# Storing the neighbour sums of a spiral scan cell by cell, with the eight images side by side

## The chip, the cores and the metric

The kernel runs on all 8 cores of one Trainium2 chip. The cores don't talk to each other: each takes 8 of the 64 images. The time is the device time in microseconds of the slowest core. The kernel before took 903.85 us (median of 3 runs, 900.06 to 904.27).

A core has a matrix engine (TensorE, PE in the profile, its weight loads PEld), VectorE (DVE), ScalarE (ACT), GpSimd (POOL) and SyncE (SP), which here issues DMAs. Each engine works through its own list in order; semaphores tie them together. An array in on-chip memory has 128 partitions, and here the partition is always the channel; what follows is the order of the elements inside one partition.

## The reference

Four layers run one after the other over `x` of shape (64, 32, 32, 128): a spiral scan, two attention layers, another spiral scan. The scans are what the change touches:

```python
g = x.reshape(B, h * w, c)
def step(g, inp):                      # 1024 steps, from the centre of the image outwards in a spiral
    ci, ni, nm, nc = inp               # the cell, its up to 4 neighbours, a mask, their number
    local = g[:, ci, :]
    neigh = (g[:, ni, :] * nm[None, :, None]).sum(axis=1) / nc
    u = jnp.concatenate([local, neigh], axis=-1)
    y_sc = jnp.tanh(u @ w1 + b1) @ w2 + b2
    return g.at[:, ci, :].set(local + y_sc[:, None] * w_y[None, :]), None
```

Each cell needs the old value of itself and of the neighbours that the spiral has not reached, and the new value of those that it has. Between the scans stand two attention layers per image, `softmax(q k^T) v` plus the input over 1024 cells; they are not changed.

## The kernel before

**Levels.** The 1024 dependent steps are sorted into 123 levels of up to 17 cells that don't depend on each other. All 8 images of a core go side by side, so a level is up to 17 x 8 = 136 columns. For each level PE multiplies the tanh of the hidden values with `w2` (`steps`, line 1480, four passes over PE), DVE adds the result to what the next level's hidden values need (`add_terms`, lines 1031 and 1033), ACT takes the tanh (`squash`, line 1284), and PE goes on with the next level. DVE also writes the new cells into `state` (`update`, line 1087). This ring of PE, DVE and ACT runs 123 times in each scan.

**What is prepared ahead.** The part of `u @ w1` that is known early comes as matrix products for a batch of one or two levels: `own_products` with the cells themselves (for most batches from `own_stage`, a copy that ACT packed, line 1451; for the others straight from `state`, line 1437) and `near_products` with the sum of the neighbours known so far, from the buffer `near` (line 1437; for the last side of the spiral `tail_products`, line 1470). `take_products` (ACT line 1259, DVE line 1050) moves them out of PSUM into `ready`, to which `add_terms` adds. PE does the near products of a batch three levels ahead of it (two from level 64 on), in its queue between the `steps` of two levels, and tops up with products of zeros (`idle_products`, line 1487).

**How `near` is made.** It has one sum for each cell and image. Most of it is made by few large additions on blocks of cells, listed once for all by `chunk_sums` and run through `first_sum` (lines 723 and 726):

- at a scan's start DVE and POOL share the cells of the first 10 levels (392 and 80 cell additions; for 5 images and then for 3), then DVE makes the additions of `OUTER_SUMS` (384 cells);
- POOL makes the rest beside the levels: 269, 684, 518 and 245 cell additions for the chunks that begin at levels 10, 26, 50 and 88, spread over slots between batches (`CHUNK_SLOTS`); the first part of a chunk, over old and new cells, is made of the largest pieces;
- neighbours that come into being only during the scan are added by `late_sums` on POOL (line 850, scaling on 857), each after the `updated` semaphore of its level. POOL's list holds them in the same row as the chunk sums, so a late sum can't begin before the chunk sums ahead of it.

A near product waits for the late sums of its batch (`late_summed`), at a chunk's first batch also for `chunk_summed` and `outer_summed`. DVE has the outer sums ahead of its first `add_terms`.

**The layout.** `state` and `near` are both `[P, IMAGES, CELLS]`: a cell and the next one of the same image are neighbours in memory, and the same cell of the next image is 1024 elements (4096 bytes) further on. Large additions (`block_of`) have the images outermost and walk through runs of cells. The products and the late sums (`by_cell`, `both`) walk through the images innermost, so each element is 4096 bytes from the last.

Of the kernel before, what the change touches and what calls it, by code (L numbers as in the profile page):

```python
# [15 lines left out]
P = 128  # L16
SIDE = 32
CELLS = SIDE * SIDE
# [5 lines left out]
IMAGES = BATCH // CORES  # L24
# [505 lines left out]
def stride(first, step, n):  # L530

    end = first + step * (n - 1) + (1 if step > 0 else -1)
    return slice(first, end if end >= 0 else None, step)


def network(nc, ctx, t):

    sb = lambda name, shape, dt=F32: ctx.enter_context(nc.sbuf_tensor(name, shape, dt))
# [8 lines left out]


    state = [sb(f"state{n}", [P, IMAGES, CELLS]) for n in range(2)]
    near = sb("near", [P, IMAGES, CELLS])  # L550

    def image(i, cells):
        return state[1][:, job_image(i), cells]

    def by_cell(buffer, first, step, n):

        return buffer[:, :, stride(first, step, n)].rearrange("p b n -> p n b")

    def both(buffer, first, step, n):

        a = by_cell(buffer, first, step, n)
        return bass.AP(tensor=a.tensor, offset=a.offset, ap=[a.ap[0], [1, 2], *a.ap[1:]])

    def rings(buffer, first, n):

# [142 lines left out]

    def block_of(buffer, images, first, distance, rows, step, n):

        a = buffer[:, images, :]
        return bass.AP(tensor=a.tensor, offset=a.offset + first,
                       ap=[a.ap[0], [CELLS, images.stop - images.start], [distance, rows], [step, n]])
# [989 lines left out]
def build_program(shapes):  # L1703
    nc = bass.Bass("TRN2", target_bir_lowering=False)
    t = {n: nc.dram_tensor(n, shape, F32, kind="ExternalInput").ap() for n, shape in shapes.items()}
    t["y_cells"] = nc.dram_tensor("y_cells", [P, IMAGES * CELLS], F32, kind="ExternalOutput").ap()
    with ExitStack() as ctx:
        network(nc, ctx, t)
    return nc
# [23 lines left out]
```

## Time and profile before

| | |
|---|---|
| median of 3 runs | 903.85 us (900.06 to 904.27) |
| the profiled execution | 902.44 us, span of its slowest core 900.9 us, so 1.5 us lie around the span |
| spans of the 8 cores | 893.3 to 900.9 us |
| PE / PEld busy | 847.6 / 561.1 us (94% / 62%) |
| DVE / ACT / POOL busy | 612.5 / 537.5 / 430.5 us (68% / 60% / 48%) |
| first scan / attention / second scan | to about 262 us / to about 660 us / to the end |

The slowest core is core 4, and all rows are of it. PE is busy in nearly the whole span, but part of that are the products of zeros, and a matmul's end in the trace is modelled, so a busy PE says little. In a scan one has to ask which engine a level waits for.

### The profile page before, as it was taken

The page shows a single profiled execution, that of the slowest core. Times are in us where ns is not written, and L with a number is a line of the kernel's source. Part 1 is how long each engine was busy: PE and PEld are TensorE (multiplying, and loading weights), DVE is VectorE, ACT ScalarE, POOL GpSimd, SP SyncE. Part 2 cuts the span into 40 slices and gives each one's busy share as a digit, 9 for nine tenths or more (in the row PEclk, how much of TensorE's full clock was granted, in tenths as well). Part 3 has the DMA queues.
Part 4 walks back from the last instruction along what each step waited for, and adds up shares of the span by engine and source line. Part 5 has one row for each costly group of instructions (what it writes and reads, how often), then busy time and mean ns, then how long its engine had stood idle before and what let it go on. Part 6 is the DMA issues. An engine that isn't in the chain of part 4 may idle for free.

```text
span 900.9 us, 21003 instructions; the slowest of 8 cores (893.3 to 900.9 us)
## 1 busy us (share of the span) xinstructions
PE 847.6 (94%) x4287; PEld 561.1 (62%) x4333; DVE 612.5 (68%) x2298; ACT 537.5 (60%) x1272; POOL 430.5 (48%) x1142
## 2 busy tenths in 40 slices
PE   2999999999998999999999999999999999999998
PEld 1767787788963444444555555554467777877875
DVE  3877776566757677777777777776376777755563
ACT  4355555334657788878878888887434555543332
POOL 2765554452101555555555555556675655445310
PEclk9999999799999899999999999999999999999999
DMA  7000000000000000000000000000000000001112
GB/s 216 6 1 2 2 3 1 2 1 8 2 19 14 7 14 15 18 11 12 14 12 10 13 14 13 13 15 2 2 2 1 2 1 2 2 13 42 32 48 60
DMA packets 18042, 15.09 MB, mean 17 GB/s; under 512 B 6528, under 2 KB 14720, under 8 KB 17920
## 3 DMA queue, kind: packets, MB, share of 16 engines
q1 hardware_dynamic: 17056, 13.22, 5.6%
q8 instruction: 42, 0.69, 0.3%
q14 instruction: 80, 0.66, 0.3%
q10 hardware_dynamic: 864, 0.53, 0.2%
HBM read 5.22 MB, written 4.33 MB: 11 GB/s over the span
## 4 chain that ended last, share of the span: by engine, by line
PE 73%; POOL 8%; issue 8%; DVE 5%; ACT 3%; DMA 2%; POOLq 0%; SPq 0%; DVEq 0%; ACTq 0%
PE psum L1437 18%; PE psum L1480 13%; PE psum L1601 11%; PE psum L1487 9%; PE psum L1560 4%; PE psum L1624 3%; PE psum L1451 3%; PE psum L1609 2%; PE psum L1607 2%; PE psum L1606 2%; POOL probs_low L883 2%; PE psum L1581 2%; POOL near L726 2%; PE psum L1639 2%; DMA state<-x_cells 1%
## 5 line engine op out<-in xcount | busy, mean ns | idle before, releaser
L1284 ACT ACTIVATE hidden<-pre,reach 128x40 f32<-128x40 f32 (+14 forms) x488 | 144.6, 342 | 228.1 <-DVE pre L1031 179.5
L883 POOL TENSOR_TENSOR probs_low<-probs,probs_high 128x512 fp32r<-128x512 f32 x128 | 163.7, 1279 | 151.6 <-DVE probs_high L1163 150.1
L850 POOL TENSOR_TENSOR near<-near,state 128x8 f32<-128x8 f32 (+4 forms) x458 | 105.6, 247 | 222.8 <-DVE state L1087 217.8
L1135 DVE TENSOR_REDUCE top<-psum 128x1 f32<-128x1024 f32 x128 | 156.1, 1224 | 64.5 <-PE psum L1581 63.5
L1480 PEld LDWEIGHTS psum<-hidden,w_wide 128*128 128x128 f32 x984 | 139.0, 192 | 76.6 <-issue 69.3
L1480 PE MATMUL psum<-hidden,w_wide 128*128 128x40 f32 (+15 forms) x984 | 153.0, 277 | 12.9 <-ACT hidden L1284 11.4
L1346 ACT ACTIVATE probs<-psum 128x512 f32<-128x512 f32 x256 | 138.5, 594 | 44.1 <-PE psum L1560 43.2
L1352 ACT ACTIVATE psum<-psum,top 128x1024 f32<-128x1024 f32 x128 | 139.3, 1088 | 27.5 <-DVE top L1135 27.5
L1487 PE MATMUL psum<-idle 128*128 128x512 bf16 (+1 forms) x505 | 143.7, 378 | 8.8 <-ACT state L1237 5.0
L1437 PE MATMUL psum<-near,w_sum 128*128 128x32 f32 (+8 forms) x728 | 147.0, 349 | 2.9 <-POOL near L850 1.7
L1437 PEld LDWEIGHTS psum<-near,w_sum 128*128 128x128 f32 x728 | 109.9, 199 | 10.4 <-issue 4.8
L1606 PE MATMUL psum<-probs_high,v_high 128*128 128x512 f32 x128 | 102.8, 803 | 0.0
L1087 DVE SCALAR_TENSOR_TENSOR state<-psum,columns,state 128x16 f32<-128x16 f32 (+8 forms) x400 | 99.0, 283 | 3.4 <-PE psum L1480 2.1
L1031 DVE TENSOR_TENSOR pre<-psum,ready 128x32 f32<-128x32 f32 (+14 forms) x476 | 85.0, 211 | 21.9 <-PE psum L1480 17.7
L1033 DVE SCALAR_TENSOR_TENSOR pre<-psum,ready 128x16 f32<-128x16 f32 (+1 forms) x182 | 31.6, 175 | 77.4 <-PE psum L1480 70.8
L1601 PE MATMUL psum<-probs,v 128*128 128x512 f32 x144 | 78.7, 629 | 2.0 <-ACT probs L1346 1.0
L1487 PEld LDWEIGHTS psum<-idle 128*128 128x128 bf16 x551 | 56.9, 113 | 36.7 <-issue 14.0
L1163 DVE CAST probs_high<-probs 128x512 fp32r<-128x512 f32 x128 | 54.4, 425 | 36.1 <-ACT probs L1346 30.7
L726 POOL TENSOR_TENSOR near<-state,near 128x80 f32<-128x80 f32 (+22 forms) x224 | 73.2, 357 | 2.2
L1050 DVE TENSOR_SCALAR ready<-psum,reach_inverse,b_inverse 128x112 f32<-128x112 f32 (+14 forms) x176 | 63.2, 386 | 3.5 <-PE psum L1437 2.0
L1601 PE MATMUL psum<-probs,state 128*128 128x512 f32 x112 | 62.0, 636 | 2.8 <-DVE state L1183 2.5
L1560 PE MATMUL psum<-kq 64*128 64x512 f32 x220 | 59.3, 503 | 3.4 <-DMA kq<-shift_row 2.8
(129 smaller groups left out, 1146.7 us busy)
## 6 DMA issues: line engine op xcount, KB each, us to landing
state<-x_cells SPq DMA_DIRECT2D x8, 512.0 KB, 12.3
kq<-kq SPq DMA_DIRECT2D x29, 128.0 KB, 2.2
y_cells<-state SPq DMA_DIRECT2D x7, 512.0 KB, 3.4
kq<-shift_row SPq DMA_DIRECT2D x61, 4.0 KB
y_cells<-state SPq DMA_DIRECT2D x2, 256.0 KB, 3.4
kq<-kq_more SPq DMA_DIRECT2D x3, 128.0 KB, 2.2
w_own<-L_conv_w ACTq DMA_DIRECT2D x2, 128.0 KB, 9.1
w_sum<-L_conv_w ACTq DMA_DIRECT2D x2, 128.0 KB, 11.9
```

The lines of the kernel that those rows point to most:

```text
L850: nc.gpsimd.tensor_tensor(target, target, by_cell(state[1 - n % 2], term, step, k), ALU.add).then_inc(late_summed, 1)
L883: nc.gpsimd.tensor_tensor(probs_low[n % 2][:], probs[u % PROBS], probs_high[n % 2][:], ALU.subtract).then_inc(probs_split, 1)
L1087: ins = nc.vector.scalar_tensor_tensor(cells, rings(y_ps(lv), column, k), wy_col[n], cells, ALU.mult, ALU.add)
L1135: nc.vector.reduce_max(top[i % 2][:, m:m + 1], rows_ps(i, m)[:], AX_X, negate=True).then_inc(row_max, 1)
L1284: nc.scalar.activation(hidden[lv % 2][h][:, 0:wide], source[:, h, 0:wide], ACT.Tanh, scale=reach[n][:, h:h + 1]).then_inc(tanh_done, 1)
L1346: nc.scalar.activation(probs[u % PROBS], keys_ps[u % 2], ACT.Exp).then_inc(probs_ready, 1)
L1352: nc.scalar.activation(rows_ps(i, m)[:], rows_ps(i, m)[:], ACT.Exp, bias=top[i % 2][:, m:m + 1], accum_out=total[i % 2][:, m:m + 1]).then_ ...
L1437: mm = nc.tensor.matmul(out, weights[:, tile(h)], cells, start=source is not near and h + column == 0, stop=source is near, skip_group_che ...
L1480: mm = nc.tensor.matmul(y_ps(lv)[:, 0:wide], w2_wide[n][h][:], hidden[lv % 2][h][:, 0:wide], start=(h == 0), stop=(h == HALVES - 1))
L1487: nc.tensor.matmul(out, idle[:, 0:P], idle[:, 0:out.shape[-1]], start=True, stop=True)
L1601: nc.tensor.matmul(mix_ps, v_exact(i)[:, t], probs[u % PROBS], start=(m == 0), stop=False).then_inc(mixed, 1)
L1606: nc.tensor.matmul(mix_ps, v_high[i % 2][:, t], probs_high[n % 2][:], start=False, stop=False)
```

## The change

`near` gets the shape `[P, CELLS, IMAGES]`: the eight images of a cell stand side by side, 32 bytes in one piece, and the next cell is 8 elements further on. `by_cell`, `both` and `block_of` build the same access patterns for it, with the loops in the same order as before. `state` keeps its layout. So the near products and the late sums now walk through `near` in runs of 8 adjacent elements; the large additions, whose loop over cells is innermost, step through `near` with 32 bytes from element to element, where it was 4, and still read `state` in runs.

```diff
     state = [sb(f"state{n}", [P, IMAGES, CELLS]) for n in range(2)]
-    near = sb("near", [P, IMAGES, CELLS])
+    near = sb("near", [P, CELLS, IMAGES])
...
     def by_cell(buffer, first, step, n):
 
+        if buffer is near:
+            return near[:, stride(first, step, n), :]
         return buffer[:, :, stride(first, step, n)].rearrange("p b n -> p n b")
 
     def both(buffer, first, step, n):
 
         a = by_cell(buffer, first, step, n)
-        return bass.AP(tensor=a.tensor, offset=a.offset, ap=[a.ap[0], [1, 2], *a.ap[1:]])
+        return bass.AP(tensor=a.tensor, offset=a.offset, ap=[a.ap[0], [IMAGES if buffer is near else 1, 2], *a.ap[1:]])
...
     def block_of(buffer, images, first, distance, rows, step, n):
 
+        if buffer is near:
+            a = near[:, :, images]
+            return bass.AP(tensor=a.tensor, offset=a.offset + IMAGES * first,
+                           ap=[a.ap[0], [1, images.stop - images.start], [IMAGES * distance, rows], [IMAGES * step, n]])
         a = buffer[:, images, :]
```

No instruction is added, removed or moved: on each of the five engines the same instructions with the same numbers of elements stand in the same order.

## Rows read from the trace of the kernel before

**Rows 1.** The chain that ended last, by line, from the page.
```profile
PE psum L1437 18%; PE psum L1480 13%; PE psum L1601 11%; PE psum L1487 9%; PE psum L1560 4%; PE psum L1624 3%; PE psum L1451 3%; PE psum L1609 2%; PE psum L1607 2%; PE psum L1606 2%; POOL probs_low L883 2%; PE psum L1581 2%; POOL near L726 2%; PE psum L1639 2%; DMA state<-x_cells 1%
```
**Rows 2.** Timeline, a PE weight load and the tanh before it (start, length).
```profile
62.43 0.40 ACT L1284 ACTIVATE hidden<-pre,reach 128x120 f32<-128x120 f32 x1 [1.29 <-DVE pre L1031]
62.94 0.58 PEld L1480 LDWEIGHTS psum<-hidden,w_wide 128*128 128x128 f32 x4 [0.36 <-issue]
```
**Rows 3.** Waits: engine, line, releaser: us in total, times, longest.
```profile
POOL near L850 <- DVE state L1087: 217.8, 175, 6.2
ACT hidden L1284 <- DVE pre L1031: 179.5, 185, 2.7
```
**Rows 4.** Timeline of PE, runs of matmul passes.
```profile
36.76 0.60 PE L1480 MATMUL psum<-hidden,w_wide 128*128 128x128 f32 x4
61.21 1.85 PE L1437 MATMUL psum<-near,w_sum 128*128 128x96 f32 x8
63.59 1.00 PE L1451 MATMUL psum<-own_stage,w_own 128*128 128x224 f32 x4
```
**Rows 5.** Timeline of ACT and PEld at level 1.
```profile
34.61 0.40 ACT L1284 ACTIVATE hidden<-pre,reach 128x128 f32<-128x128 f32 x1 [1.14 <-DVE pre L1031]
36.53 0.65 PEld L1480 LDWEIGHTS psum<-hidden,w_wide 128*128 128x128 f32 x4
```
**Rows 6.** Timeline around level 10: POOL, PE, ACT, PEld.
```profile
51.31 4.99 POOL L726 TENSOR_TENSOR near<-state 128x1536 f32<-128x1536 f32 x7
56.78 1.91 PE L1437 MATMUL psum<-near,w_sum 128*128 128x96 f32 x8 [0.42 <-POOL near L850]
57.43 0.40 ACT L1284 ACTIVATE hidden<-pre,reach 128x120 f32<-128x120 f32 x1 [1.31 <-DVE pre L1031]
58.25 0.69 PEld L1480 LDWEIGHTS psum<-hidden,w_wide 128*128 128x128 f32 x4
```
**Rows 7.** Timeline ahead of level 28: POOL, PE.
```profile
92.92 3.63 POOL L726 TENSOR_TENSOR near<-state 128x232 f32<-128x232 f32 x3
97.96 1.70 PE L1437 MATMUL psum<-near,w_sum 128*128 128x64 f32 x8 [0.37 <-POOL near L850]
```
**Rows 8.** Groups by shape (POOL: 50 to 200 us): busy us, mean ns, idle before.
```profile
L1087 DVE SCALAR_TENSOR_TENSOR state<-psum,columns,state 128x72 f32<-128x72 f32 x64 | 21.7, 339 | 0.0
L1087 DVE SCALAR_TENSOR_TENSOR state<-psum,columns,state 128x8 f32<-128x8 f32 x46 | 10.4, 226 | 2.1 <-PE psum L1480 2.1
L1031 DVE TENSOR_TENSOR pre<-psum,ready 128x80 f32<-128x80 f32 x32 | 7.6, 236 | 6.3 <-PE psum L1480 4.9 <-DVE ready L1033 1.4
L1031 DVE TENSOR_TENSOR pre<-psum,ready 128x8 f32<-128x8 f32 x32 | 3.7, 156 | 0.0
L850 POOL TENSOR_TENSOR near<-near,state 128x40 f32<-128x40 f32 x9 | 3.0, 330 | 9.4 <-DVE state L1087 9.4
L850 POOL TENSOR_TENSOR near<-near,state 128x8 f32<-128x8 f32 x68 | 14.2, 220 | 8.0 <-DVE state L1087 6.6
L726 POOL TENSOR_TENSOR near<-state 128x1536 f32<-128x1536 f32 x1 | 3.0, 2994 | 0.0
L726 POOL TENSOR_TENSOR near<-state 128x1216 f32<-128x1216 f32 x1 | 2.4, 2390 | 0.0
```
**Rows 9.** Start: DVE timeline; stretch, `near` alone: PE, PEld, DVE, POOL busy.
```profile
27.79 5.99 DVE L726 TENSOR_TENSOR near<-state,near 128x112 f32<-128x112 f32 x21
26.40:33.70 7.30, 3.28 (x24) 3.19 (x25) 7.09 (x23) 7.01 (x18) 1.00 0.10 12
```
**Rows 10.** Groups by shape that wait for near products.
```profile
L1259 ACT ACTIVATE ready<-psum,b_inverse,reach_inverse 128x128 f32<-128x128 f32 x12 | 5.2, 446 | 1.5 <-PE psum L1437 1.5
L1050 DVE TENSOR_SCALAR ready<-psum,reach_inverse,b_inverse 128x112 f32<-128x112 f32 x16 | 5.6, 388 | 1.7 <-PE psum L1437 1.7
```
**Rows 11.** Stretches, tanh alone: length, ACT busy (x), granted clock, DMA share, GB/s.
```profile
165.00:175.00 10.00, 2.73 (x10) 0.50 0.01 3
177.00:187.00 10.00, 3.54 (x13) 1.00 0.00 0
```

## The prediction

> **What bounds the kernel now.** I read the chain first, then what PE's work in a scan waits for, then the rates of each engine on `near`. The chain puts 18% of the span on line 1437, the products of `near` and `state` [rows 1]. That invites a large gain, and it is misleading. The ends of matmuls are modelled and overlap, so the chain runs on along PE even where PE had been waiting. The weight loads say who was late: at level 12 the first tanh ends at 62.43 + 0.40 = 62.83 and the first weight load of `steps` starts at 62.94, 0.11 us later, after an idle time of 0.36 us that is booked as "issue" [rows 2]. 0.11 us is the shortest time from a tanh to its load that I found, and nearly all levels show it. So a level is as long as the ring tanh, `steps`, DVE's additions, tanh; the near product lies in the gap. The waits say the same: ACT waits 179.5 us for DVE's `pre`, POOL's late sums wait 217.8 us for DVE's update [rows 3], while PE's waits for POOL are short and sit at few places. I look for places where PE, POOL or DVE is late.
>
> **The product itself.** Eight passes over `near` (96 and 144 columns, 120 on average) take 1.85 us, four passes over the packed `hidden` of 128 columns 0.60 us, four over the packed `own_stage` of 224 columns 1.00 us [rows 4]. Eight passes at the packed rate are at most 2 x 0.60 = 1.20 us: a near product of a wide batch becomes some 0.7 us shorter. It still reads no packed operand but runs of 8 elements with gaps; no row shows such runs, so between 0 and 0.7 us; I take 0.7, the nearest packed row. Where the ring sets the pace this is worth nothing. It is worth something at these places:
>
> - Level 1: the tanh ends at 35.01, the load starts at 36.53 [rows 5]; PE is late by 1.4 us, with near and own products ahead of it. Up to 0.7 us in each scan, if DVE isn't late instead (below).
> - Level 10: tanh to 57.83, load at 58.25 [rows 6], late by 0.3 us beyond the 0.11.
> - Narrow batches behind about 155 us: ACT waits 1.5 us in all before the takes of 128 columns and DVE 1.7 us before those of 112 [rows 10], with small waits at other widths. Passes of 80 to 128 columns would be shorter by up to half, which covers most of this: -2.5 us over both scans. From none of it to all and the small ones: 0 to -3.5.
>
> **The additions on blocks.** These pay. Their inner loop now takes a step of 8 elements in `near`, on the output and, after the first part, on one input. No row has this step; the nearest are those with a step of 4096 bytes. On DVE the update, which steps on one input and the output, costs (339 - 226) / 64 = 1.77 ns for one more element, the packed addition (236 - 156) / 72 = 1.11 ns: +0.66. On POOL the late sum with all three operands stepping costs (330 - 220) / 32 = 3.44 ns, the packed addition (2994 - 2390) / 320 = 1.89 ns: +1.55 [rows 8]. On POOL one or two of three operands will step, so I take two thirds, +1.0 ns. The bounds are 0 and +1.55 for both engines.
>
> The page "Vector Engine (DVE) Microarchitecture Reference" of the Trainium skill, section 5.2, says that a port streams at full rate only in runs of at least two adjacent 4-byte words, and gives 1.05 ns per column packed, 1.71 with the output hopping 4 KiB and 2.50 with the output alone stepping 24 words. The update rows agree with its first two figures in kind; for a short step it says more than I take. By +1.45 ns instead of +0.66 the DVE terms below would grow by 8.3 us over both scans.
>
> **Where these additions are late.** Elements are counted from the lists of the code, eight to a cell.
>
> 1. Start. Before its first `add_terms` DVE makes 392 + 384 cell additions in scan one, 6208 elements; in scan two those of five images were made during attention, which leaves 392 x 3 + 384 x 8 = 4248. At +0.66 ns: +4.1 and +2.8 us. There is no idle time in it: the outer sums end at 27.79 + 5.99 = 33.8 us [rows 9], and the next pre and tanh of level 1 follow at once. Cover is PE's lateness of 1.4 us at level 1 [rows 5], also taken for scan two. Left: +2.7 and +1.4. That uses up the gain of the near product there.
> 2. Beside it: between 26.4 and 33.7 us DVE and POOL are both at work on `near` for 7.09 and 7.01 of 7.30 us [rows 9]; single instructions there are stretched by the other engine. POOL does some 250 cells (2000 elements) up to the end of this, +2.0 us, and late sums for the first batches queue behind it. I take half as reaching the ring: +1.0 in each scan. From 0 to 2.
> 3. Level 10: seven additions of chunk 26 (264 cells, 2112 elements) run from 51.31 for 4.99 us, without a pause, ahead of two late sums for which PE already waits 0.42 us [rows 6]. +2.1 us on POOL, less 0.7 for the shorter product: +1.4 in each scan, 2.8 in all.
> 4. Level 28: the three largest pieces of the next chunk (218 cells, 1744 elements) take 3.63 us from 92.92, with the late sums behind; PE waits 0.37 us for them at 97.96 [rows 7]. +1.7 less 0.6: +1.1 in each scan, 2.2 in all.
>
> The other chunk sums fill slots of less than 2.5 us between two updates, and POOL waits there for DVE [rows 3]; that idle time hides +0.2 to +0.8 us each. The cover is gone if POOL comes out of level 10 far behind. The additions that run during the last attention steps are as much stepped, but under 300 elements at a time; PE sets the pace there; 0, at most +1.
>
> **Sum.** 2.7 + 1.4 + 2.0 + 2.8 + 2.2 - 2.5 = +8.6 us on the profiled execution of 902.44 us: 911.0. The median shown is 1.4 us above that execution, so 912.5 us.
> Bounds. With +1.55 ns everywhere: start 9.6 - 1.4 = 8.2 and 6.6 - 1.4 = 5.2, item 2 at 1.5 in each, level 10 (3.3 - 0.7) x 2 = 5.2, level 28 (2.7 - 0.6) x 2 = 4.2, gain -2.5: +23.3, or 927. With no cost: -0.7 x 2 at level 1, -0.3 x 2 at level 10, -2.5 to -3.5 behind 155 us: about -5, or 899.
>
> **Rivals.**
> A. The step of 32 bytes costs nothing: addition rates stay, only the near products get shorter. For it: POOL's rates at few elements hardly depend on the order. Against it: both engines show a price for a stepping operand [rows 8]. 899 us, faster than before; it decides if the 1024-element addition of DVE stays under about 1.3 us. Chance 0.17.
> B. The costs come as forecast, and PE's waits at the start and at level 10 bring the clock down besides. In one stretch of 10 us here the granted clock was 0.50, and 10 tanhs ran instead of 13 in the stretch at 1.00 behind it [rows 11]: 3 tanhs, 1.5 levels of 1.6 us, so 2.4 us lost. Two such stretches more: 917 us. For it: the shorter products leave PE emptier in the wide levels, too. Against it: the number of columns multiplied stays the same. Chance 0.15.
> C. Runs of 8 elements don't speed up PE, and the additions pay: without -2.5 and without the 0.7 and 0.6 of levels 10 and 28: +8.6 + 2.5 + 1.4 + 1.2 = 13.7, or 917.5 us. Chance 0.08.
> The forecast has 0.60.
>
> **Numbers.** 0.5% of 903.85 is 4.5 us, about what a measurement of this kernel tells from no change: faster is under 899.3, slower over 908.4. Of rival A I put about half under 899.3; the other half, and 0.08 of the forecast at small costs, are the same. Faster 0.09, same 0.16, slower 0.75. The range reaches from A to the bound with all costs high, 899 to 927; the forecast's own is 907 to 922.
>
> **What would show it.** In the changed profile: near products of 8 passes at 1.2 us instead of 1.85, with the load of `steps` still 0.11 us behind the tanh in most levels and more "issue" idle ahead of it. DVE's addition of 1024 elements at 1.9 us or more, outer sums ending past 37 us; POOL's 1536 elements at 4.5 us; the wait of PE for line 850 at level 10 grown from 0.4 to 2.5 us; no more DVE waits for line 1437 behind 155 us. The forecast is wrong if additions keep their rate (A), or if in wide levels the ring itself becomes shorter: then PE had been setting its pace, which the 0.11 us say it did not.

## The result and the profile after

The changed kernel takes 904.95 us (median of 20 runs), the kernel before 903.31 us (20 runs beside them). The ratio is 1.0026, with a 95% interval of 1.0016 to 1.0037: about 2.3 us slower, a loss that is real and small. The forecast was 912.5 us, 8.6 us slower. The time lies below the 907 to 922 us that the forecast gave itself. The direction was right, the size was nearly four times too large. The direction is partly luck: the experiments show two effects of 6 to 8 us each that nearly cancel, and the forecast had both wrong in size.

The experiments also led to a version that beats both kernels: with the new layout for the near sums of level 26 on alone, the kernel is 7.5 us faster than before.

Lines of `kernel.py` are shifted by 6: L732 is L726 of before, L1443 is L1437, L1486 is L1480. The chain that ended last in the kernel after, by line, from the page of its slowest core, 7 (span 903.5 us; before it was core 4 with 900.9), to be held against [rows 1]; under it the group of the near products:

```profile
PE psum L1486 12%; PE psum L1607 11%; PE psum L1443 8%; PE psum L1493 7%; PE psum L1566 4%; DVE near L732 3%; DVE pre L1039 3%; PE psum L1630 3%; DVE pre L1037 3%; ACT hidden L1290 3%; PE psum L1615 2%; PE psum L1613 2%; PE psum L1612 2%; POOL probs_low L889 2%; PE psum L1587 2%
...
L1443 PE MATMUL psum<-near,w_sum 128*128 128x32 f32 (+8 forms) x728 | 110.8, 290 | 4.4 <-POOL near L732 2.0
```

The products of that line fell from 18% to 8% of the chain, and VectorE's block additions, which were in none of the listed places before, now hold 3%. Rows of TensorE's timeline after (start, length), which answer [rows 4] and [rows 6]:

```profile
31.36 4.20 PE L1443 MATMUL psum<-near,w_sum 128*128 128x16 f32 x20 [2.01 <-POOL near L732]
...
56.32 1.18 PE L1443 MATMUL psum<-near,w_sum 128*128 128x96 f32 x8
...
61.39 1.18 PE L1443 MATMUL psum<-near,w_sum 128*128 128x96 f32 x8 [0.40 <-POOL near L856]
```

Eight passes over `near` take 1.18 us, where they took 1.85 and 1.91: the forecast's 0.7 us, nearly to the digit. At 31.36 the first near products have waited 2.01 us and then take 4.20 us for 20 passes; the granted clock falls to half at 31.7 us, just behind their start, until 38.5. The same row of before, on core 3, at full clock:

```profile
28.86 2.55 PE L1437 MATMUL psum<-near,w_sum 128*128 128x16 f32 x20 [0.50 <-POOL near L726]
```
GpSimd in after around level 10, to be held against [rows 6], and ahead of level 28, against [rows 7]:

```profile
55.92 5.00 POOL L732 TENSOR_TENSOR near<-state 128x1536 f32<-128x1536 f32 x7
60.87 0.37 POOL L856 TENSOR_TENSOR near<-near,state 128x8 f32<-128x8 f32 x2
...
97.17 3.66 POOL L732 TENSOR_TENSOR near<-state 128x232 f32<-128x232 f32 x3
```

5.00 us for the seven pieces that took 4.99, and 3.66 for the three that took 3.63. The 5.0 us that the forecast put at these two places don't exist. VectorE at the start of scan 2 on core 3, first of the kernel before, then of the kernel after:

```profile
656.86 1.21 DVE L726 TENSOR_TENSOR near<-state 128x1024 f32<-128x1024 f32 x1
658.17 6.73 DVE L726 TENSOR_TENSOR near<-state,near 128x112 f32<-128x112 f32 x21
```

```profile
662.85 2.06 DVE L732 TENSOR_TENSOR near<-state 128x1024 f32<-128x1024 f32 x1
665.01 8.38 DVE L732 TENSOR_TENSOR near<-state,near 128x112 f32<-128x112 f32 x21
```

The 1024-element addition has gone from 1.21 to 2.06 us, +0.83 ns for each element, and the outer sums as a whole from 7.94 to 10.44 us. That is 2.5 of the 3.46 us by which level 1 of scan 2 now follows level 0 later (3.11 us before, 6.57 after).

**Where the time went along the kernel.** For each trace I took the end of the tanh of a level (or of an attention job's last exponential) on all eight cores and their median, and subtracted that of the kernel before. This takes out much of what one core's clock adds by chance, but each column is a single execution. The columns are the kernel after and the experiments below; all in us.

| place (time before) | after | products alone | additions alone | levels 0-9 | levels 10-25 | 0-25 | 26 on |
|---|---|---|---|---|---|---|---|
| scan 1, level 1 (35.1) | +5.8 | -0.4 | +5.0 | +2.5 | +2.8 | +5.3 | -0.2 |
| level 9 (55.6) | +4.5 | -1.6 | +4.2 | +1.1 | +1.6 | +4.4 | -0.1 |
| level 57 (155.2) | +3.7 | -2.4 | +4.2 | +1.2 | +1.8 | +4.5 | -0.4 |
| level 122 (259.2) | +1.8 | -3.8 | +3.0 | +1.2 | +1.7 | +4.5 | -2.2 |
| attention, ahead of the first additions (609.0) | +2.8 | -3.5 | +3.3 | +2.2 | +2.7 | +5.0 | -2.5 |
| scan 2, level 0 (665.9) | +5.3 | -3.0 | +6.5 | +3.5 | +3.2 | +7.4 | -2.0 |
| level 1 (669.0) | +8.7 | -2.9 | +9.9 | +4.3 | +6.0 | +10.8 | -2.0 |
| level 9 (689.4) | +8.2 | -4.0 | +9.7 | +3.3 | +5.5 | +10.5 | -1.8 |
| level 57 (787.5) | +7.4 | -4.8 | +9.6 | +3.4 | +5.2 | +10.2 | -2.2 |
| the end (896.5) | +4.7 | -7.0 | +8.0 | +2.5 | +4.2 | +9.6 | -4.9 |

Three steps up (each scan's first level, and the attention jobs beside which VectorE adds), and a slow way down. The table ends at +4.7, the timed ratio at +2.3. Most of that gap is the chance of two single executions and not the choice of the middle core. Over all cores of the undisturbed timed runs the mean span is 897.5 us before and 900.2 after, +2.7. The profiled execution of before happened to be a short one in the middle (median core 896.5 us), that of after a long one (901.2). On the same measure the six experiments of the table, in its order, stand at -7.9, +5.8, +2.4, +1.7, +7.1 and -6.2 us. So the last row is 0.1 to 2.5 us too high in every column. The way down behind level 57 of scan 2 is too steep by about 1 us in every column: in the trace of before six of eight cores are at half clock for a while around level 60 there, and the three kernels whose products at these levels are as long as before still come down by 0.6 to 1.0 us. The rows are good for where something happens, less for its last microsecond.

### The profile page after: what moved, and what is told of

It is laid out like the page before. It is cut to its first block, busy times and chain, and to the rows that moved or that the text cites. A ratio compares the mean times of both kernels' runs of the same rounds, so it can differ in the third digit from the quotient of the medians.

```text
span 903.5 us, 21049 instructions; the slowest of 8 cores (898.1 to 903.5 us)
## 1 busy us (share of the span) xinstructions
PE 827.6 (92%) x4333; PEld 541.2 (60%) x4333; DVE 622.7 (69%) x2298; ACT 536.8 (59%) x1272; POOL 439.7 (49%) x1142
## 4 chain that ended last, share of the span: by engine, by line
PE 58%; DVE 16%; issue 11%; POOL 6%; ACT 5%; DMA 2%; DVEq 1%; SPq 0%; POOLq 0%; ACTq 0%
PE psum L1486 12%; PE psum L1607 11%; PE psum L1443 8%; PE psum L1493 7%; PE psum L1566 4%; DVE near L732 3%; DVE pre L1039 3%; PE psum L1630 3%; DVE pre L1037 3%; ACT hidden L1290 3%; PE psum L1615 2%; PE psum L1613 2%; PE psum L1612 2%; POOL probs_low L889 2%; PE psum L1587 2%
## 5 line engine op out<-in xcount | busy, mean ns | idle before, releaser
L856 POOL TENSOR_TENSOR near<-near,state 128x8 f32<-128x8 f32 (+4 forms) x458 | 97.3, 228 | 215.3 <-DVE state L1093 210.0
L1486 PEld LDWEIGHTS psum<-hidden,w_wide 128*128 128x128 f32 x984 | 136.6, 190 | 101.2 <-issue 98.7
L1486 PE MATMUL psum<-hidden,w_wide 128*128 128x40 f32 (+15 forms) x984 | 157.6, 282 | 35.1 <-ACT hidden L1290 33.5
L1493 PE MATMUL psum<-idle 128*128 128x512 bf16 (+1 forms) x551 | 152.3, 374 | 5.2 <-ACT state L1243 4.0
L1443 PE MATMUL psum<-near,w_sum 128*128 128x32 f32 (+8 forms) x728 | 110.8, 290 | 4.4 <-POOL near L732 2.0
L1443 PEld LDWEIGHTS psum<-near,w_sum 128*128 128x128 f32 x728 | 95.8, 199 | 8.1 <-issue 6.3
L732 POOL TENSOR_TENSOR near<-state,near 128x80 f32<-128x80 f32 (+22 forms) x224 | 86.1, 416 | 2.3
L1493 PEld LDWEIGHTS psum<-idle 128*128 128x128 bf16 x551 | 55.6, 111 | 33.8 <-issue 12.7
```

The source lines that it names most:

```text
L732: return op.tensor_tensor(sums, ins[0], ins[1] if before == 0 else sums, ALU.add)
L1443: mm = nc.tensor.matmul(out, weights[:, tile(h)], cells, start=source is not near and h + column == 0, stop=source is near, skip_group_che ...
L1486: mm = nc.tensor.matmul(y_ps(lv)[:, 0:wide], w2_wide[n][h][:], hidden[lv % 2][h][:, 0:wide], start=(h == 0), stop=(h == HALVES - 1))
L1493: nc.tensor.matmul(out, idle[:, 0:P], idle[:, 0:out.shape[-1]], start=True, stop=True)
```

## The experiments

All ratios are to the kernel before, run beside them. Medians of before lay between 902.4 and 903.5 us.

**Products alone.** The near products read the old state as if it were stored cell by cell, the additions stay as they were. The kernel leaves out that the near sums enter the result.

```diff
-            products(n, batch, w1_sum[n], near).then_inc(products_done, 1)
+            products(n, batch, w1_sum[n], near, state[n % 2] if n or BATCHES[batch].start < TAIL_BATCH else near
+                     ).then_inc(products_done, 1)
...
+        return buffer[:].rearrange("p b n -> p (b n)").rearrange("p (n b) -> p n b", b=IMAGES)[:, stride(first, step, n), :]
```

> The kernel before, in which TensorE's near products read the old state as if it were stored cell by cell; every sum is made and stored image by image as before, but is not used (left out: that the near sums enter the result, except from level 88 of scan 1 on). Theory 1 (the loss is VectorE's and GpSimd's block additions at the two starts, the gain is TensorE's shorter near products along the levels, worth more than I forecast): in the two traces the distance after minus before shrank by 4.0 us from level 1 to level 122 of scan 1 and by 4.0 us over scan 2, so this kernel should be 5 to 8 us faster than before, ratio 0.991 to 0.9945. Theory 2 (that shrinking is TensorE's clock, which the single executions met at other places, and the products themselves are hidden by the ring): 0 to 3 us faster, as my sum had it (2.5 behind 155 us and 1.4 before), ratio 0.9965 to 1.0.

Measured: 894.31 us, ratio 0.9909 (0.9889 to 0.9929), 8.2 us faster. Theory 1 holds, and even its figure was a little low. The clock isn't the whole of it: 19 core spans out of 48 in the timed runs had a mean granted clock of 0.998 or more, with a mean of 887.2 us; such cores before had 893.7 us. So 6.5 us of the gain are there at full clock. The table shows at which levels: in scan 1 by level 9 already -1.6, another 0.8 up to level 57 and 1.4 behind it.

**Additions alone.** The reverse: everything as in after, but the near products read `state` image by image, and again the near sums don't enter the result.

> The kernel after, in which the near products read the old state image by image, at the pace of before; all sums are made and stored cell by cell (left out: that they enter the result, except from level 88 of scan 1 on). Theory 1: the three places where the distance grew (5.8 us by level 1 of scan 1, 2.5 in the last attention jobs, 3.4 at the start of scan 2) stay, and nothing is given back: 8 to 12 us slower than before, ratio 1.009 to 1.013. Theory 2 (the clock): a loss of 2 to 4 us, ratio 1.002 to 1.0045. The sum of this run's and the product run's differences should come out at the 2.3 us of the whole change, if the two parts don't act on each other.

Measured: 907.64 us, ratio 1.0062 (1.0038 to 1.0085), 5.6 us slower; on the medians +8.0, where theory 1 wanted 8 to 12; by the timed runs it is below that. The loss lies at the three places it named. But -8.2 and +5.6 make -2.6 and not +2.3, and on the medians -7.0 and +8.0 make +1.0 and not +4.7. The two parts do act on each other; the next runs say where.

**Levels 0 to 9 alone, and level 26 on alone.** A second, small buffer holds the one kind of cells, so that both layouts stand side by side.

```diff
+FEW = {PLACE[c]: 10 * RING[c] + POSITION[c] for c in LEVEL if LEVEL[c] < 10}
+    near_few = sb("near_few", [P, max(FEW.values()) + 1, IMAGES])
```

> Cell by cell only for the near sums of levels 0 to 9 (the ones made at the start of each scan); the rest as before. Theory 1 (the loss is at the starts alone): nearly the whole loss and little of the gain, 6 to 9 us slower, ratio 1.007 to 1.010. My forecast's own terms for this part (start +4.1 in both scans, +1.0 twice, less 0.7 twice at most): +4 to +6, ratio 1.0045 to 1.007. Rival (the loss lies along the whole scan, in GpSimd's chunk sums, as my items 3 and 4 had it): less than 4 us slower.

> Cell by cell only for the near sums of level 26 on, which GpSimd makes during the scan; those of levels 0 to 25 stay image by image (in a buffer with 1768 bytes between two images instead of 4096). Theory 1 (GpSimd's additions with an output in steps of 32 bytes cost nothing on the path, and TensorE gains): the distance shrank by 2.3 us from level 27 to level 122 of scan 1 and by 3.0 us in scan 2, so 3 to 6 us faster than before, ratio 0.993 to 0.9965: better than both kernels. My forecast's terms (item 4 +1.1 twice, gain 2.5): within 0.5 us of before, ratio 0.9995 to 1.0005. The clock theory: no difference either.

Measured: levels 0 to 9 905.59 us, ratio 1.0028 (1.0008 to 1.0049), so +2.5, neither the +6 to +9 of theory 1 nor the +4 to +6 of my own terms. The rival's figure (less than 4) came in, but not its reason: the loss is at the starts all the same, and more than half of the loss there belongs to the outer sums, which are of levels 10 to 25. Level 26 on: 895.63 us, ratio 0.9917 (0.99 to 0.9934), -7.5 us, more than any theory had. 19 of its 40 timed core spans were at full clock, with a mean of 890.2 us, 3.5 below before. The other 4 us of the slowest core I put down to the clock by subtraction: a mean core of the timed runs is at half clock for 6 us instead of 15. In the trace of before two cores stand at half clock between levels 50 and 68 of scan 1 and take 35.3 us for them instead of 32.6, and six do so around level 60 of scan 2 and take up to 21.5 us for eleven levels instead of 19.0. In this kernel, and in after, none does, and these levels take 31.9 and 18.0 us on every core. The other traces show how much of that is chance. Of the nine kernels with short products from level 26 on, 4 cores of 72 have such a stretch between levels 46 and 75 of scan 1 and none in scan 2; of the five with the products of before, 14 cores of 40 in scan 1 and 11 in scan 2, six of these in the one trace of before. So with the shorter products it is rarer, and the trace of before overstates by how much.

What TensorE gains there is to be read from two timelines (start, length), first of before, core 3, then of level 26 on, core 2:

```profile
159.29 1.14 PE L1437 MATMUL psum<-near,w_sum 128*128 128x128 f32 x4 [0.19 <-POOL near L857]
159.60 0.59 ACT L1284 ACTIVATE hidden<-pre,reach 128x64 f32<-128x64 f32 x2 [1.05 <-DVE pre L1031]
160.26 0.40 PE L1487 MATMUL psum<-idle 128*128 128x512 bf16 x1
160.49 0.55 PE L1480 MATMUL psum<-hidden,w_wide 128*128 128x64 f32 x4
161.54 0.59 ACT L1284 ACTIVATE hidden<-pre,reach 128x64 f32<-128x64 f32 x2 [0.55 <-DVE pre L1031]
```

```profile
159.52 0.68 PE L1471 MATMUL psum<-near,w_sum 128*128 128x128 f32 x4
159.90 0.59 ACT L1318 ACTIVATE hidden<-pre,reach 128x64 f32<-128x64 f32 x2 [1.05 <-DVE pre L1065]
160.04 0.38 PE L1521 MATMUL psum<-idle 128*128 128x512 bf16 x1
160.39 0.65 PE L1514 MATMUL psum<-hidden,w_wide 128*128 128x64 f32 x4
161.53 0.59 ACT L1318 ACTIVATE hidden<-pre,reach 128x64 f32<-128x64 f32 x2 [0.71 <-DVE pre L1065]
```

The near product began 0.3 us ahead of the tanh, and an idle product stands behind it. Before, the two together outlast the tanh: `steps` begins 0.89 us after the tanh has begun. Then it is 0.49 us, and the level takes 1.63 us instead of 1.94. With the whole of the new layout it is levels 2, 3, 5, 11, 29, 41, 47, 59, 61, 66, 68, 70, 90 and 91, in one scan or both, that become 0.1 to 1.1 us shorter on cores at full clock.

**Levels 10 to 25 alone.**

> Cell by cell only for the near sums of levels 10 to 25 (128 of the 228 made by VectorE behind its first sums, the rest by GpSimd); all else as before. Theory 1 (the clean cost is VectorE's rate: 1.21 to 2.06 us for the 1024-element form and 6.73 to 8.38 us for the 21 others in one trace): level 1 comes 2.5 to 2.7 us later in scan 2, with the loss of the cells of levels 0 to 9 (0.8) making up the 3.5 of the whole change; over the whole kernel 5 to 6 us slower less 0.8 (level 11, 0.4 in each scan), so ratio 1.004 to 1.006. If the losses of this kernel, of levels 0 to 9 (2.5) and the gain of level 26 on (-7.5) don't add up to the 2.3 of the whole change, that is, if this one is below 1.004, then the rest is an interaction, most likely of the clock.

Measured: 904.99 us, ratio 1.0025 (1.001 to 1.004), +2.3. Level 1 of scan 2 follows level 0 2.7 us later than before, as the rates said, and the interval just touches the 1.004 expected. But the parts now sum to 2.5 + 2.3 - 7.5 = -2.7.

**Idle products where TensorE waits.** The kernel after, with the clock held up at the starts.

```diff
+                idle_products([4, 0][n])
                 pe.wait_ge(first_summed[engine], (n + 1) * len(GROUPS) * len(FIRST_SUMS[engine]))
...
                     own_products(n, batch)
+                if lv == 0:
+                    idle_products([6, 8][n])
```

> The kernel after, with idle products of 512 columns (about 0.3 us each) where TensorE waits at the starts: 4 ahead of the first near products of scan 1, and 6 (scan 1) or 8 (scan 2) behind those of level 0. Theory A (a part of the loss is TensorE's clock: it drops to the half while TensorE waits for the longer additions, on all 8 cores at 30 to 41 us and at 672 to 683 us in the trace of after and on 3 and 0 cores there in that of before): those stretches go, level 1 of scan 1 comes about 0.5 to 1 us earlier than in after and levels 1 to 9 of scan 2 take 19.3 us instead of 19.9, total 1 to 2 us less than after: ratio to before 1.0005 to 1.0015. Theory B (the loss is VectorE's time alone, the clock changes nothing on the path): ratio 1.002 to 1.003, or more where the idle products come in the way.

Measured: 903.9 us, ratio 1.0016 (1.0003 to 1.003), 1 us less than after, in intervals that overlap. The trace is clearer than the time. The stretch from 32 to 42 us, core 7, of `near` alone (columns: length, PE, PEld, DVE and POOL busy, granted clock, DMA share, GB/s), after and then with the idle products:

```profile
32.00:42.00 10.00, 5.79 (x27) 5.49 (x27) 7.68 (x20) 8.26 (x20) 0.67 0.00 0
```

```profile
32.00:42.00 10.00, 3.08 (x26) 2.86 (x26) 7.62 (x20) 8.26 (x20) 1.00 0.01 2
...
42.00:46.00 4.00, 1.61 (x8) 1.26 (x7) 0.00 (x0) 3.54 (x13) 0.57 0.01 2
```

In this stretch TensorE does almost the same work (26 matmuls of 27) in 3.08 us instead of 5.79. The half-speed stretch isn't gone, as the last line shows: it comes later and is half as long, 3.4 us instead of 6.8. At the start of scan 1 seven of the eight cores keep one of 3.4 us, where after has 6.8 to 13.7; at that of scan 2 two cores do, where after has all eight. The tanh of level 1 comes only 0.3 us earlier (medians +5.5 against +5.8), less than the 0.5 to 1 of theory A: VectorE's queue sets it, not TensorE. In scan 2 levels 1 to 9 take 19.30 us on all cores instead of 19.9, as expected. So the clock costs the kernel after about 1 us at the starts that this remedy gets back, in the time no more than the noise; theory A holds there, at its lower end. Eleven of the 96 timed core spans of this kernel were at full clock, with a mean of 897.6 us: 3.9 above such cores before. That is the nearest there is to the price of the whole change where the clock takes no part.

**The order of the loops.** The block additions walk the images innermost: first on both engines, then on VectorE alone.

```diff
-                           ap=[a.ap[0], [1, images.stop - images.start], [IMAGES * distance, rows], [IMAGES * step, n]])
+                           ap=[a.ap[0], [IMAGES * distance, rows], [IMAGES * step, n], [1, images.stop - images.start]])
...
-                       ap=[a.ap[0], [CELLS, images.stop - images.start], [distance, rows], [step, n]])
+                       ap=[a.ap[0], [distance, rows], [step, n], [CELLS, images.stop - images.start]])
```

> The kernel after, in which the block additions walk the eight images innermost: the near sums are then written and read in runs of 8 elements side by side, and the state hops 4096 bytes at each element (before, and in after, the state goes along its cells and only near hops). Theory A (what costs is a hop at each element, whichever operand makes it): the 1024-element form stays near 2.0 us, no difference to after, ratio 1.001 to 1.005. Theory B (the 4096-byte hop at each element is dearer than the 32-byte one, on two inputs): 2.5 us and more for that form, GpSimd's large forms grow from 3.0 us too, ratio over 1.008. Theory C (a written run of 8 is free and a read hop costs nothing): 1.2 us again, ratio below 0.997.

Measured: 920.21 us, ratio 1.0193 (1.0169 to 1.0218), +17.4. VectorE's 1024 elements took 2.0 us (theory A), GpSimd paid (theory B); none of the three was right for both. Groups of GpSimd by shape (busy us, mean ns), core 4, after and then with the images innermost, there with VectorE's long form:

```profile
L732 POOL TENSOR_TENSOR near<-state,near 128x80 f32<-128x80 f32 x16 | 6.6, 419 | 0.3
...
L732 POOL TENSOR_TENSOR near<-state 128x1536 f32<-128x1536 f32 x2 | 6.0, 3022 | 0.0
...
L732 POOL TENSOR_TENSOR near<-state 128x1216 f32<-128x1216 f32 x2 | 4.9, 2430 | 0.0
```

```profile
L732 POOL TENSOR_TENSOR near<-state 128x1536 f32<-128x1536 f32 x2 | 11.1, 5539 | 0.0
...
L732 POOL TENSOR_TENSOR near<-state 128x1216 f32<-128x1216 f32 x2 | 8.8, 4415 | 0.0
...
L732 POOL TENSOR_TENSOR near<-state,near 128x80 f32<-128x80 f32 x16 | 6.6, 420 | 0.3
...
L732 DVE TENSOR_TENSOR near<-state 128x1024 f32<-128x1024 f32 x2 | 4.0, 1986 | 0.0
```

A stepping output costs GpSimd next to nothing (3022 ns, 2994 before [rows 8]); inputs that step cost it (5539 - 3022) / 1536 = 1.64 ns for each element. The levels show what my items 3 and 4 would have looked like: level 12 of scan 1 is 3.1 us later than in after, although level 9 is 1.3 us earlier, and level 30 is another 3.8 us later. A part of that can be the clock: here the granted clock was half for 39 us of a core's span, 7 to 10 of them between levels 9 and 46 on every core.

> The kernel after, with only VectorE's block additions walking the eight images innermost; GpSimd's walk the cells innermost as in after. In the run with both engines' so, level 1 of scan 1 came 1.8 us earlier than in after and that of scan 2 0.4 us sooner behind level 0, but GpSimd's large forms took 5.5 us instead of 3.0, and levels 10 and 28 came 4 and 3.6 us later. Theory (GpSimd pays for a state read that hops at each element, VectorE pays alike for either order): levels 10 and 28 are as in after, 1 to 2 us less than after in all, ratio 1.0 to 1.0015. Rival (the 15 us of that run came from VectorE's order too): over 1.005.

Measured: 902.97 us, ratio 0.9993 (0.9975 to 1.0011): nearly 3 us less than after, more than the 1 to 2 expected, by the order of the loops on one engine. Levels 10 and 28 are as in after, so the loss of the run before was GpSimd's. Level 1 of scan 1 comes 3.0 us earlier than in after. VectorE at the start of scan 2, core 3:

```profile
663.87 2.16 DVE L733 TENSOR_TENSOR near<-state 128x1024 f32<-128x1024 f32 x1
666.13 7.68 DVE L733 TENSOR_TENSOR near<-state,near 128x112 f32<-128x112 f32 x21
```

The long form costs as much as in after (2.16 and 2.06), but the 21 smaller ones took 7.68 us instead of 8.38, where both `near` operands now run in pieces of 8. Of the 3.0 us at level 1 not much stays: levels 1 to 9 of scan 1 then take 20.3 us instead of 19.1, so 1.8 us are left at level 9.

**Levels 0 to 25.** Everything but level 26 on.

> Cell by cell for the near sums of levels 0 to 25, the rest as before: what the whole change does, less its level 26 and on. The kernels with levels 0 to 9 (+2.5 us), 10 to 25 (+2.3) and 26 on (-7.5) add up to -2.7, but the whole measured +2.3. Theory (two prices: at full clock the parts do add up, and the difference is how long TensorE's clock is halved, 15 us of a core's span before, 23 in after, 6 with level 26 on alone): cores that ran at full clock or nearly so are 4 us longer than such cores before (893.7), halved clock some 22 to 28 us a core, total 5 to 7 us slower than before, ratio 1.0055 to 1.008; level 26 on is then worth 3 to 4.5 us on top of it (after), where it was worth 7.5 alone. Rival (levels 0 to 9 and 10 to 25 act on each other at the starts, through VectorE's queue): 8 us and more, ratio over 1.009. Rival (simple addition): +4.8, ratio 1.0053, and after should then be at -2.7, which it isn't.

Measured: 911.02 us, ratio 1.0079 (1.0059 to 1.0099), +7.1 us, with 25 us of half clock on a mean core: at the upper end of what was expected. No core ran at full clock, so the theory's other figure wasn't tested, and the table shows that the clock isn't the main reason. Level 26 on adds up in the traces: 9.6 - 4.7 = 4.9 us on top of this kernel, 4.9 alone. In the timed runs it is 4.8 and 7.5 for the slowest core and 4.4 and 6.2 for the mean one, and a mean core's half clock goes down by 2 us on top of this kernel, by 9 alone. For these 2 us, within the intervals of some 1.8 us on each ratio, the theory may be right; that stays open. What doesn't add up by more than that is levels 0 to 9 and 10 to 25 with each other: +2.5 and +4.2, but together +9.6, 2.9 too much (3.0 on the mean core of the timed runs). In scan 1 they add up to level 1 (2.5 + 2.8 = 5.3) and no longer at level 9 (1.1 + 1.6 = 2.7, but 4.4); from level 0 to 9 of scan 2 they miss by 1.1 us. The reason is a slack that can be used only once. Before, TensorE is late behind level 1, and levels 1 to 9 take 20.46 us on cores at full clock. When level 1 comes later, TensorE has caught up and they take 19.1 to 19.3; when its products are shorter, the same. The three kernels get back 1.4, 1.2 and 0.9 us there, the last no more than the others although it has both. The first two experiments show it again: with the products alone these levels take 19.3 us at full clock, with the additions alone 19.2 to 19.9 and half clock for a part of it, with both 19.1. The rival, that the two groups act on each other at the starts, was right in that; it named VectorE's queue for it, and it is TensorE's.

**Cell by cell wherever GpSimd makes the sums.** The version of level 26 on, and the rings 0 to 7 of levels 10 to 25 as well.

> As the kernel with level 26 on cell by cell, and also the cells of rings 0 to 7 in levels 10 to 25, which GpSimd adds and VectorE doesn't touch: a version that takes TensorE's gain wherever GpSimd makes the sums. Theory: level 11 took 2.66 us before and 2.25 in after in both scans because TensorE's near products come late there; a part of that 0.4 twice comes on top: ratio 0.991 to 0.992, 0 to 0.8 us below the version with level 26 on. Rival (level 11's gain needs the outer rings too): the same as that version, 0.9917.

> The version with level 26 on and rings 0 to 7 of levels 10 to 25 cell by cell, once more, beside the run above on the same chip: 0.9911 again (0.989 to 0.9935).

Measured: 894.93 us, ratio 0.9911 (0.9888 to 0.9934), and again 895.69 us, 0.9917 (0.9891 to 0.9943). It beats both kernels by 7 to 10 us. Against level 26 on alone the difference of 0.7 us or less can't be told from none in the time; in the traces level 11 is shorter by 0.25 us, and the 27 full-clock spans of 40 have a mean of 889.6 us (890.2).

**All but the outer rings.** The same with levels 0 to 9 added, VectorE's share of them with the images innermost.

> Cell by cell for all near sums but those of the outer rings in levels 10 to 25 (VectorE's 22 additions behind its first sums, which stay image by image); VectorE's first sums walk the eight images innermost, GpSimd's the cells. Theory (what the start costs is VectorE's outer sums, 2.5 us, more than its first sums, whose 16 additions of the second group took 2.43 us with the images innermost, as before, against 3.15 with the cells innermost): level 1 comes 1 to 1.5 us later than before, levels 1 to 9 take 19.1 us instead of 20.5, so each scan nets 0 to -0.4 against the version with GpSimd's cells alone, and the additions during attention cost 0.8 (2 with the halved clock): 0 to 2 us slower than that version, ratio to before 0.991 to 0.994. Rival (the gain of levels 1 to 9 is had in full): below 0.990.

Measured: 898.81 us, ratio 0.9948 (0.9926 to 0.9969), just outside the 0.991 to 0.994 expected: 3.1 us more than the version beside it. In scan 1 levels 1 to 9 give nothing on six cores (20.3 to 21.1 us; 19.1 on two), with TensorE at half clock around 30 us on seven of the eight, and during the last attention jobs 1.9 us are lost on the medians, against 0.5 in the version beside it. Levels 0 to 9 don't pay in this form either.

## Why the prediction was right and wrong, step by step

**The product: right in size, wrong in where it counts.** 1.18 us for eight passes instead of 1.85, as taken. The sentence that nearly all levels have their load 0.11 us behind the tanh [rows 2] is true: on core 3 of before the load comes within 0.13 us at 218 of 244 levels. The step that failed is what I concluded from it, that the near product is worth something only at the places of my list. At levels 46, 58, 60, 89 and 90 the load came 0.2 to 0.5 us behind the tanh, and the level after each became shorter; level 46 is a wide one, ahead of the narrow batches of the list. At full clock the levels from 57 on are 1.4 and 1.7 us shorter in the two scans, so 3.1 us against the 2.5 of the term; between levels 9 and 57 another 0.8 us is gained in each scan, of which I had counted only a part, as cover at levels 10 and 28. Not all of that is the product's. The late sums walk `near` in runs now too, and GpSimd makes them 10 to 42 ns faster each, which neither the forecast nor the experiments set apart. Groups by shape on core 3, before and after:

```profile
L850 POOL TENSOR_TENSOR near<-near,state 128x16 f32<-128x16 f32 x140 | 33.2, 246 | 75.0 <-DVE state L1087 75.0
L850 POOL TENSOR_TENSOR near<-near,state 128x40 f32<-128x40 f32 x18 | 5.9, 330 | 18.8 <-DVE state L1087 18.8
```

```profile
L856 POOL TENSOR_TENSOR near<-near,state 128x16 f32<-128x16 f32 x140 | 30.6, 227 | 72.4 <-DVE state L1093 72.1
L856 POOL TENSOR_TENSOR near<-near,state 128x40 f32<-128x40 f32 x18 | 5.2, 288 | 18.2 <-DVE state L1093 18.1
```

The run with the additions alone has these late sums and the products of before, and at full clock it is 0.6 us shorter than before from level 57 of scan 2 on; the run with the products alone, whose late sums are the old ones, is 1.3 us shorter there, after 1.7. So behind level 57 the product is the larger part and the late sums seem to be the rest. What else the forecast lacked is that the new layout also makes half-speed stretches rarer: in the time of the slowest core level 26 on was worth 7.5 us, not 2.5. The chain's 18% [rows 1] had pointed at more than I took, and I argued it away.

**Item 1, the start: right in place, undersized in rate.** Forecast +0.66 ns for each element, measured +0.83 on the 1024-element form. With 0.8 ns the 6208 and 4248 elements make 5.0 and 3.4 us instead of 4.1 and 2.8; level 1 is in fact 5.8 us later in scan 1, and in scan 2 it follows level 0 3.5 us later, with item 2. The page "Vector Engine (DVE) Microarchitecture Reference" of the Trainium skill, section 5.2, gave 1.05 ns per column packed and 2.50 for an output that steps 24 words; the trace has 1.21 / 1.024 = 1.18 ns and 2.06 / 1.024 = 2.01 ns for a step of 8 words, so the measurement lies between my term and the page's.

**The cover of 1.4 us at level 1: right in size in scan 1, too early.** It doesn't shorten the loss at level 1 but what follows: levels 1 to 9 of scan 1 take 19.08 us instead of 20.46. In scan 2 they take 19.9 instead of 20.36, only 0.5 us less, and 19.3 where the idle products hold the clock up. I had taken the cover off at level 1 and written that it uses up the near product's gain; the experiment with levels 0 to 25 shows that it is used up, once.

**Item 2, both engines at the start:** +1.0 in each scan. Scan 1 has 5.8 - 5.0 = 0.8 us beyond VectorE's own rate, scan 2 nothing (3.5 against 3.4). Even the 0.8 isn't shown to be this item's: with the same additions and the old products level 1 is 5.0 us later.

**Items 3 and 4, GpSimd at levels 10 and 28: the failed step that decides the size.** 2.8 + 2.2 = 5.0 us forecast, nothing measured (5.00 us for 4.99, 3.66 for 3.63). I gave the step of two or three operands together [rows 8] to one or two of them in equal parts. The price is on the inputs alone. Where `near` is an input too, it shows: of the form with 232 elements, groups by shape on core 3, first before, then after:

```profile
L726 POOL TENSOR_TENSOR near<-state,near 128x232 f32<-128x232 f32 x4 | 2.4, 607 | 0.0
L726 POOL TENSOR_TENSOR near<-state,near 128x368 f32<-128x368 f32 x2 | 1.7, 874 | 0.0
```

```profile
L732 POOL TENSOR_TENSOR near<-state,near 128x232 f32<-128x232 f32 x4 | 3.2, 811 | 0.0
L732 POOL TENSOR_TENSOR near<-state,near 128x368 f32<-128x368 f32 x2 | 2.4, 1184 | 0.0
```

+0.88 and +0.84 ns for each element; these pieces lie in slots where GpSimd waits for VectorE, and are hidden as I had said. The page "GPSIMD Engine Reference" of the Trainium skill, section 7, names reads of SBUF with a step of more than 8 bytes as dearer, by half. By this rule the seven pieces at level 10, which read `state` packed, cost nothing more, and the trace agrees (5.00 us for 4.99); I hadn't weighed it. Without items 3 and 4 the sum would have been +3.6 us.

**Attention: priced at 0, at most +1.** At full clock the attention job beside the largest additions takes 23.06 us instead of 22.27, +0.8, and only where levels 0 to 9 are cell by cell. On seven of eight cores of the profiled execution of after the clock also fell to half there, and it was 24.3 to 25.6 us, which makes the +2.5 of the table; before, it fell there on one core. TensorE in before and after, core 3, at the place:

```profile
622.25 0.22 PE L1649 MATMUL psum<-ident_r,shift 128*16 128x128 f32 x1 [1.46 <-POOL shift L920]
```

```profile
625.79 0.22 PE L1655 MATMUL psum<-ident_r,shift 128*16 128x128 f32 x1 [2.14 <-POOL shift L926]
```

TensorE waits 0.7 us longer for the job's shift, ahead of which VectorE has its largest additions, of 400 and 405 elements. I had said that they have under 300 elements and that TensorE sets the pace there; neither is so at this place.

**The rivals.** A (32 bytes cost nothing) is true for GpSimd's output and false for VectorE, so it was half right, and the forecast's 5 us of error are its half. B, the clock, happened at the places named (all cores are at half clock around 35 us, seven or eight again around 630 and 675), yet costs about 1 us at the starts, since TensorE isn't what is late there; what I hadn't seen is that the shorter products make such stretches rare around level 60, so that clock and product gain together there. C is out, by the 1.18 us of the products.

**In sum,** on the medians: +5.8, -1.3, -0.8, -1.9 in scan 1, +1.0 between (a half-clock stretch at 290 us that some cores meet in every kernel), +2.5 in attention, +3.4, -0.5, -0.8, -2.7 in scan 2: +4.7 in two single executions, +2.7 on the mean core and +2.3 on the slowest in the timed runs. About 1 us of the last step is the clock of the trace of before. The kernel after has 23 us of half clock on a mean core against 15, but never had a core at full clock in 20 timed runs; with the idle products it did, and was 3.9 us above before. By that figure, an estimate, the clock hides 3.9 - 2.3 = 1.6 us of what the change costs: after is at half clock for longer, but where it costs less. How the loss would split on other executions stays open.

## What to carry to other kernels

A layout change has one price for each engine that touches the array and for each side, read or written: look for rows where only the operand in question steps, and don't split a row where all step. Where several engines share the making of an array, the layout can be chosen for the part that each makes: here the sums of the engine whose output steps for nothing went over to the consumer's layout, and that part alone is worth 0.8 to 0.9%. A slack of the consumer covers a delay of the producer or is removed by a shorter product, but never both; and a short latency at nearly all levels is no proof that nothing is to be gained at the few others, where a gain of 0.1 to 1.1 us each added up to more than the term.

## What the runs showed of the hardware

- GpSimd: output in steps of 32 bytes 3022 ns for 1536 elements, packed 2994; inputs hopping 4096 bytes at each element 5539.
- VectorE: output in steps of 32 bytes 2.06 us for 1024 elements, packed 1.21; inputs hopping 4096 bytes with the output in runs of 8, 2.16.
- TensorE: eight f32 passes over 96 and 144 columns in runs of 8 elements 1.18 us, with 4096 bytes between elements 1.85 and 1.91.
- TensorE's granted clock fell to half on all cores of after at each scan's start, where TensorE waits (2.01 us on core 7, clock 0.67 from 32 to 42 us); with idle products of 512 columns there seven cores still had a stretch of 3.4 us in scan 1 and two in scan 2. Between levels 46 and 75 of scan 1 it fell on 14 of 40 cores with the long near products and on 4 of 72 with the short ones.
- GpSimd: a late sum of 40 elements 288 ns with `near` in runs of 8 elements and `state` hopping 4096 bytes, 330 ns with both hopping.
